# Reading the head sums on ScalarE and reordering VectorE's work in the expert loop of a two-layer mixture-of-experts kernel

## The edit

VectorE no longer reads the head sums from PSUM. ScalarE reads them twice, as absolute value (aq) and as they are (qs), after it has made the next tile's pre-activation and its tanh; TensorE waits for these two reads, and not for VectorE, before it writes to that part of PSUM again. ScalarE also adds the small constant to exp(-ig) (eige), so that one VectorE operation, max(aq + eps, eige), gives the normaliser with the constant in it. VectorE makes the first half of the next tile's activation ahead of the normaliser and the second half after cc; c2 = cc * cc and c2v = var * c2 become ccv = var * cc and c2v = ccv * cc. VectorE's small operations from the head sums to c2ve go from eight to six.

```diff
--- before.py
+++ after.py
@@ -53,7 +53,7 @@
 IB = ON + CH
 REC = IB + NH
 
-K, CELL_QK = 7, 5
+K = 5
 R2I, R2G, R2H, R2Y = 12, 2, 3, 4
 N2 = LNT[1]
 GATE, UP, DOWN, REC2 = 0, I, 2 * I, 2 * I + CH * D
@@ -218,12 +218,14 @@
         nig0 = sb("nig0", [P, HV, NH])
         nig = sb("nig", [P, HV, NH])
         eig = sb("eig", [P, HV, NH])
-        negqk = sb("negqk", [P, HV, NH])
         nrm = sb("nrm", [P, HV, NH])
-        nrm6 = sb("nrm6", [P, HV, NH])
         rn = sb("rn", [P, HV, NH])
         cc = sb("cc", [P, HV, NH])
-        c2 = sb("c2", [P, HV, NH])
+        aq = sb("aq", [P, HV, NH])
+        qs = sb("qs", [P, HV, NH])
+        eige = sb("eige", [P, HV, NH])
+        ccv = sb("ccv", [P, HV, NH])
+        celleps = sb("celleps", [P, 1])
         var = sb("var", [P, HV * NH])
         c2v = sb("c2v", [P, HV, NH])
         c2ve = sb("c2ve", [P, HV, NH])
@@ -279,6 +281,7 @@
             "conv_psum", "v_psum", "z_psum", "kqca_psum", "ig_psum", "qk_psum", "vT_tile_psum"))
         s_pre, s_thc, s_cask, s_thz, s_eig = (sem(n) for n in (
             "pre_ready", "tanh_conv", "skip_ready", "tanh_z", "exp_ig"))
+        s_qks = sem("qk_read")
         s_nig0, s_nig, s_cell, s_sq, s_var, s_c2ve, s_rh, s_ss = (sem(n) for n in (
             "nig0_ready", "nig_ready", "cell_step", "squares_ready", "var_ready", "c2ve_ready", "rstd_h", "scale_ready"))
         s_ca, s_prod, s_zz, s_vs, s_h1, s_hs = (sem(n) for n in (
@@ -510,6 +513,7 @@
                                  pattern=[[-1, P]], channel_multiplier=1))
             g.memset(picked[:], 0.0)
             g.memset(neghalf[:], -0.5)
+            g.memset(celleps[:], CELL_EPS)
             g.memset(zrow[:], 0.0).then_inc(s_fid, 1)
             done(g.memset(blockmask[:], 1.0))
             select(blockmask[:], [[-QB, NB]], 0, 1)
@@ -762,6 +766,8 @@
                     act.wait_ge(s_nig, s + 1)
                     at_least(act, s_cell, K * (s - 1) + 1)
                     a.activation(eig[:, 0:halves(s)], nig[:, 0:halves(s)], ACT.Exp).then_inc(s_eig, 1)
+                    act.wait_ge(s_eig, 2 * s + 1)
+                    a.activation(eige[:, 0:halves(s)], eig[:, 0:halves(s)], ACT.Identity, bias=celleps[:, 0:1]).then_inc(s_eig, 1)
                 if active1(1):
                     j = s + 1
                     b, r = j % 2, j % RB
@@ -773,6 +779,12 @@
                                      bias=rbuf[:, r, CB + c:CB + c + 1]).then_inc(s_pre, 1)
                     act.wait_ge(s_pre, CH * j + CH)
                     a.activation(first(thc[:, b], j), first(pre[:, b], j), ACT.Tanh, scale=0.5).then_inc(s_thc, 1)
+                if active1(0):
+                    n = halves(s)
+                    act.wait_ge(s_qk, s + 1)
+                    at_least(act, s_cell, K * s)
+                    a.activation(aq[:, 0:n], QK[1 - s % 2][:, 0:n], ACT.Abs).then_inc(s_qks, 1)
+                    a.activation(qs[:, 0:n], QK[1 - s % 2][:, 0:n], ACT.Copy).then_inc(s_qks, 1)
                 if active1(-2):
                     at_least(act, s_scat[0][(s - 2) % RY], scattered(s - 2 - RY))
                 if active1(2):
@@ -1005,7 +1017,7 @@
                     ins.then_inc(s_a, 1)
                     pe.wait_ge(s_yx, s + 1)
                     at_least(pe, s_h1, s - 1)
-                    at_least(pe, s_cell, K * (s - 1) + CELL_QK)
+                    at_least(pe, s_qks, 2 * s)
                     for h in range(halves(s)):
                         ins = t.matmul(VP[b][:, h, 0:I + NH], xin(s)[:, h * P:(h + 1) * P],
                                        rbuf[:, r, WV:WV + I + NH], start=True, stop=False, skip_group_check=True)
@@ -1347,37 +1359,34 @@
                     v.scalar_tensor_tensor(nig0[:, 0:n], IG[b][:, 0:n], -1.0, rbuf[:, r, IB:IB + NH].unsqueeze(1).to_broadcast([P, n, NH]),
                                            ALU.mult, ALU.subtract).then_inc(s_nig0, 1)
                     dve.wait_ge(s_nig0, s + 1)
-                    at_least(dve, s_eig, s)
+                    at_least(dve, s_eig, 2 * s)
                     v.tensor_scalar(nig[:, 0:n], nig0[:, 0:n], EXP_MAX, None, ALU.min).then_inc(s_nig, 1)
                     dve.wait_ge(s_sq, s + 1)
                     v.tensor_reduce(var[:, 0:n * NH], sq[:, 0:n, :].rearrange("p h t -> p (h t)").rearrange("p (k d) -> p k d", d=DH), AXX, ALU.add)\
                         .then_inc(s_var, 1)
-                    dve.wait_ge(s_qk, s + 1)
-                    dve.wait_ge(s_eig, s + 1)
-                    v.scalar_tensor_tensor(negqk[:, 0:n], QK[nb][:, 0:n], -1.0, eig[:, 0:n], ALU.mult, ALU.max).then_inc(s_cell, 1)
-                    dve.wait_ge(s_cell, base + 1)
-                    v.tensor_tensor(nrm[:, 0:n], negqk[:, 0:n], QK[nb][:, 0:n], ALU.max).then_inc(s_cell, 1)
-                    dve.wait_ge(s_cell, base + 2)
-                    v.tensor_scalar(nrm6[:, 0:n], nrm[:, 0:n], CELL_EPS, None, ALU.add).then_inc(s_cell, 1)
-                    dve.wait_ge(s_cell, base + 3)
-                    v.reciprocal(rn[:, 0:n], nrm6[:, 0:n]).then_inc(s_cell, 1)
-                    dve.wait_ge(s_cell, base + 4)
-                    v.tensor_tensor(cc[:, 0:n], QK[nb][:, 0:n], rn[:, 0:n], ALU.mult).then_inc(s_cell, 1)
-                    dve.wait_ge(s_cell, base + CELL_QK)
-                    v.tensor_tensor(c2[:, 0:n], cc[:, 0:n], cc[:, 0:n], ALU.mult).then_inc(s_cell, 1)
+                    dve.wait_ge(s_eig, 2 * s + 2)
                 if ahead:
                     dve.wait_ge(s_thc, s + 2)
                     at_least(dve, s_ig, s)
                     at_least(dve, s_cask, s)
                     ca_chunk(nb, 0, halves(s + 1) * P)
                 if up:
-                    dve.wait_ge(s_cell, base + 6)
-                    dve.wait_ge(s_var, s + 1)
-                    v.tensor_tensor(c2v[:, 0:n], var[:, 0:n * NH].rearrange("p (h k) -> p h k", h=n), c2[:, 0:n], ALU.mult).then_inc(s_cell, 1)
+                    dve.wait_ge(s_qks, 2 * s + 1)
+                    v.scalar_tensor_tensor(nrm[:, 0:n], aq[:, 0:n], CELL_EPS, eige[:, 0:n], ALU.add, ALU.max).then_inc(s_cell, 1)
+                    dve.wait_ge(s_cell, base + 1)
+                    v.reciprocal(rn[:, 0:n], nrm[:, 0:n]).then_inc(s_cell, 1)
+                    dve.wait_ge(s_cell, base + 2)
+                    dve.wait_ge(s_qks, 2 * s + 2)
+                    v.tensor_tensor(cc[:, 0:n], qs[:, 0:n], rn[:, 0:n], ALU.mult).then_inc(s_cell, 1)
                 if ahead:
                     ca_chunk(nb, 1, halves(s + 1) * P)
                 if up:
-                    dve.wait_ge(s_cell, base + 7)
+                    dve.wait_ge(s_cell, base + 3)
+                    dve.wait_ge(s_var, s + 1)
+                    v.tensor_tensor(ccv[:, 0:n], var[:, 0:n * NH].rearrange("p (h k) -> p h k", h=n), cc[:, 0:n], ALU.mult).then_inc(s_cell, 1)
+                    dve.wait_ge(s_cell, base + 4)
+                    v.tensor_tensor(c2v[:, 0:n], ccv[:, 0:n], cc[:, 0:n], ALU.mult).then_inc(s_cell, 1)
+                    dve.wait_ge(s_cell, base + 5)
                     v.tensor_scalar(c2ve[:, 0:n], c2v[:, 0:n], EPS, None, ALU.add).then_inc(s_c2ve, 1)
                 if back:
                     dve.wait_ge(s_vt, s)
```

## The computation

```python
conv_act = conv * sigmoid(conv)                 # conv = x_m * conv_w + conv_b
q, k, v = headwise(conv_act, q_w), headwise(conv_act, k_w), headwise(x_m, v_w)
ig = concatenate([q, k, v]) @ ig_w + ig_b
qk = sum(qh * kh, -1) * DH ** (-0.5)            # one number per row and head, 4 heads
normalizer = maximum(abs(qk), exp(-ig))
h = (qk / (normalizer + CELL_EPS))[..., None] * vh
var = mean(square(h - mean(h)), -1)
hn = (h - mean(h)) * rsqrt(var + LN_EPS) * on_w
hs = (hn + skip_w * conv_act) * silu(z)
out = x + hs @ w_down
```

## Where the time went without the edit

| | |
|---|---|
| time, median of 3 runs | 395.47 us (393.66 to 396.83) |
| profiled execution, own time | 395.25 us |
| its span | 393.5 us |
| PE busy | 316.8 us (81%) |
| DVE busy | 263.0 us (67%) |
| POOL busy | 213.0 us (54%) |
| ACT busy | 168.4 us (43%) |
| granted TensorE clock from 158.68 to 225 us | 0.90 |

### Profiler output for the unedited kernel

The page is one execution under the profiler, slowest core; times in us unless marked ns, Lnnn a source line. Parts: engine busy times, 40 slices in busy tenths (PEclk is TensorE's granted clock), DMA queues, the critical chain, the costliest instruction groups (busy, mean ns, idle before and its releaser), DMA issues.

```text
span 393.5 us, 6611 instructions
## 1 busy us (share of the span) xinstructions
PE 316.8 (81%) x1789; PEld 241.5 (61%) x1789; DVE 263.0 (67%) x876; ACT 168.4 (43%) x482; POOL 213.0 (54%) x242
## 2 busy tenths in 40 slices
PE   0929977999988798888797877876998899999920
PEld 0829853877877677777687864353554557666610
DVE  4768991688866787767776882774875565554506
ACT  3706942465454454454444640152121135656510
POOL 4999617347766576664575544150566403555530
PEclk9999999999999999999967895998999999999975
DMA  5399978022432223332234411500111221222134
GB/s 134 136 322 279 116 109 298 17 94 97 150 124 101 101 96 105 141 121 94 92 116 145 156 34 35 199 0 2 34 46 44 60 61 36 79 77 82 42 104 192
DMA packets 32884, 41.99 MB, mean 107 GB/s; under 512 B 9040, under 2 KB 24080, under 8 KB 32720
## 3 DMA queue, kind: packets, MB, share of 16 engines
q1 hardware_dynamic: 28400, 32.59, 28.7%
q0 software_dynamic: 4256, 8.74, 7.6%
q10 hardware_dynamic: 192, 0.23, 0.2%
HBM read 15.90 MB, written 10.32 MB: 67 GB/s over the span
## 4 chain that ended last, share of the span: by engine, by line
issue 32%; PE 26%; POOL 13%; DVE 12%; DMA 7%; ACT 5%; another core or an unknown queue 4%; SPq 0%; POOLq 0%; DVEq 0%; ACTq 0%
PE psum L990 8%; POOL yrows L654 7%; PE psum L1037 5%; PE psum L1010 5%; PE psum L1015 3%; DMA xrows<-xn 2%; PE psum L1031 2%; POOL headsum L530 2%; DVE x L1405 2%; DVE wraw L1394 2%; PE psum L1047 2%; DMA x<-in_L_attn_hidden_states 1%; DMA blocks<-yrows 1%; POOL centre L531 1%
## 5 line engine op out<-in xcount | busy, mean ns | idle before, releaser
L620 POOL TENSOR_TENSOR rh<-c2ve,neghalf 128x8 f32<-128x8 f32 (+1 forms) x23 | 34.1, 1482 | 48.7 <-DVE c2ve L1381 46.1
L595 POOL DMA_INDIRECT xg<-xrows,gidx x39 | 40.5, 1039 | 20.7 <-issue 11.3
L654 POOL DMA_INDIRECT yrows<-yx,blocks x31 | 29.7, 957 | 37.5 <-ACT yx L834 32.9
L606 POOL DMA_INDIRECT yrows<-yx,sidx x39 | 39.4, 1010 | 11.7 <-issue 9.0
L990 PE MATMUL psum<-yx,blocks 128*128 128x256 f32 (+1 forms) x184 | 45.2, 371 | 0.5 <-ACT yx L785 0.5
L990 PE MATMUL psum<-wraw,blocks 128*128 128x256 f32 (+1 forms) x92 | 23.1, 377 | 17.3 <-DVE wraw L1394 16.7
L990 PEld LDWEIGHTS psum<-yx,blocks 128*128 128x128 f32 x184 | 30.9, 202 | 2.3 <-ACT yx L785 0.7
L1073 PE MATMUL psum<-x1T,rec 128*128 128x512 f32 x64 | 29.9, 601 | 2.9 <-DVE wraw L1422 2.9
L1117 PE MATMUL psum<-rec,yx 128*128 x62 | 32.0, 597 | 0.0
L990 PEld LDWEIGHTS psum<-wraw,blocks 128*128 128x128 f32 x92 | 15.3, 201 | 24.8 <-issue 23.0
L1405 DVE SCALAR_TENSOR_TENSOR x<-blocks,wh,x 128x128 f32<-128x128 f32 x56 | 16.1, 353 | 18.2 <-DMA blocks<-yrows 17.9
(11 more groups left out here) (221 smaller groups left out, 811.1 us busy)
## 6 DMA issues: line engine op xcount, KB each, us to landing
blocks<-rec SPq DMA_DIRECT2D x23, 523.0 KB
blocks<-yrows SPq DMA_DIRECT2D x7, 512.0 KB, 5.3
blocks<-wd SPq DMA_DIRECT2D x23, 128.0 KB
wraw<-in_L_attn_w_up SPq DMA_DIRECT2D x1, 2048.0 KB, 18.1
blocks<-xslots SPq DMA_DIRECT2D x31, 64.5 KB
xslots<-zrow SPq DMA_DIRECT2D x1, 1984.0 KB, 19.7
x<-in_L_attn_hidden_states SPq DMA_DIRECT2D x4, 256.0 KB, 5.2
rec<-in_L_ffn_w_gate SPq DMA_DIRECT2D x1, 1024.0 KB, 16.8
```

The lines of the kernel that those rows point to most:

```text
L595: g.indirect_dma_start(xg[:, b, h, :], None, xrows, bass.IndirectOffsetOnAxis(ap=gidx[0][:, unit(j) + h:unit(j) + h + 1], axis=0)).then_in ...
L606: g.indirect_dma_start(yrows[0], bass.IndirectOffsetOnAxis(ap=sidx[0][:, unit(j) + h:unit(j) + h + 1], axis=0), yx[:, (j + 2) % RY, 0, h * ...
L620: g.tensor_tensor(rh[:, 0:n], c2ve[:, 0:n], neghalf[:, 0:n * NH].rearrange("p (h k) -> p h k", h=n), ALU.pow).then_inc(s_rh, 1)
L654: g.indirect_dma_start(yrows[1], bass.IndirectOffsetOnAxis(ap=xin2[:, j % R2I, D:D + 1].bitcast(U32), axis=0), yb2[:, j % R2Y, :], None).t ...
```

## On the chip

The kernel now needs 1.3% more time.

| | before | after |
|---|---|---|
| time, median of 39 runs each | 396.69 us | 399.48 us |
| ratio after/before, 95% interval | | 1.0129 (1.0107 to 1.0151) |
| profiled execution, own time and span | 395.25, 393.5 us | 400.21, 398.3 us |

The kernel became slower by 1.3%; 390.5 us had been forecast.

The account below looks back on a forecast made before the run. Two loops bound a tile: breaking the first alone would gain about 0.7 us, some 16 us in 23 tiles, but the second then binds, shortened 0.2 us a tile, 4.6 us. Forecast 390.5 us, 385 to 395.5 with 8 chances in 10.

Parts of the forecast that it names:

- the head sums' arrival: First loop, tile shown: VectorE stands idle 1.64 us until the head sums are there at 161.00.
- the sum: Second loop, line 1357 to c2ve: 2.08 us becomes about 1.65 us, plus some 0.25 us on ScalarE.
- a gain of 0.2 us a tile: Second loop shortened by about 0.2 us a tile, 4.6 us over 23 tiles; more where its waits leave slack.
- The loop that binds: Second loop: head sums, c2ve, GpSimd's power (1.68 us), ss, scaled values (0.68 us), transposes ahead of the next head sums.
- The first half of the next activation: First loop, VectorE: no longer waits for the head sums, so starts near 160.4 instead of 162.15.
- TensorE's wait for it: First loop: TensorE's waits before the next KQ projection, 15.8 us over the loop; the change breaks this loop.
- ScalarE's price: Second loop: absolute value on ScalarE goes in front, 0.20 us and a hand-over, some 0.25 us.
- The danger that was named: ScalarE's queue: three more small activations and the head-sum wait delay the next inputs' copy 0.2 us a tile; about 400 us.

## Afterwards

### Why the prediction was wrong

**The main cause.** The kernel became 1.3% slower (a median of 399.5 us) where 390.5 us had been forecast. The change trades a path that runs beside ScalarE's tanh for one that runs behind it. In the kernel before, VectorE could start the normaliser as soon as TensorE's head sums were there, at best 1.0 us after TensorE began them, and it was done with it at 2.2 us, with the next tile's tanh done beside it at 1.6 us; a big tile then took 7.1 us. In the changed kernel VectorE waits for that tanh first (23.6 us in 21 tiles), the tanh ends at 1.93 us, and ScalarE reads the head sums only behind its pre-activation and tanh, 1.83 us after their start at the earliest in the middle of the loop. No big tile in the middle of the loop gets under 7.8 us. With the gathers of rows left out of both kernels the head sums come early (0.99 to 1.04 us in the kernel before), and the difference stands alone: a big tile 7.08 us before and 7.81 after, a small one 4.7 to 5.0 and 5.5, and 373.9 against 389.7 us in all. In the full kernels head sums that come late hide much of it. VectorE's order is enough for the loss: with it alone in the kernel before, gathers and all, the kernel took 393.5 and 394.5 us against a median of 388.4 us, 1.4% more.

**Where the head sums' arrival was taken for fixed.** The arrival of the head sums is the time from TensorE's first matmul of them to the first operation that reads them. The prediction read one tile, in which they came 2.46 us after their start, and counted every tile so. That is the step that failed. With it went the new wait for the tanh, 1.18 us in the tile shown, for which the sum has no price: it costs nothing beside late head sums, and up to 0.7 us a tile beside early ones. In the same profile, of fifteen big tiles the arrival was 1.0 to 1.1 us in two, 1.5 in four and 2.4 to 2.5 in nine. A big tile of before mostly takes about 6.1 us and the arrival: 7.15 us with 1.06, 7.57 with 1.46, 8.56 with 2.46. The changed kernel takes 7.81 us up to an arrival of 1.83, so it loses up to some 0.7 us with early arrivals and gains only beyond about 1.7.

**Where the gain was right.** For late arrivals the sum held: with 2.4 to 2.5 us a big tile of the changed kernel took 8.1 to 8.3 us in the middle of the loop, where one of before took 8.56. The forecast was a gain of 0.2 us a tile, and it was 0.24 to 0.47. The loop that binds was not the one named, though: the prediction followed c2ve through GpSimd's power and the scaled values back to TensorE. What TensorE waited for was nearer: VectorE's h1, the two operations right behind c2ve, without which the next tile's values may not be written. In the changed kernel that matmul started 1.06 or 1.07 us behind the start of c2ve, with c2ve early or late, and in the kernel before 1.04 or 1.05 us behind it. The first half of the next activation was forecast at 1.86 us behind the head sums' start and came at 2.02; TensorE's wait for it fell from 15.8 to 5.7 us. But in the profiled pair later arrivals of 3.16 and 3.84 us in two tiles of the changed kernel (8.8 and 9.5 us), whose cause no run shows, and the floor of 7.8 us ate this up: 15 tiles took 121.5 us before and 121.4 after.

**Where ScalarE's price was set too low.** The way through ScalarE was charged 0.25 us: one operation of 0.20 and a hand-over. The operation was even shorter, 0.16 to 0.18 us. What it costs is its place in an in-order queue. Behind the tanh, the head sums wait until 1.83 us. Ahead of it, the tanh waits: with the reads put first in ScalarE's queue and the normaliser first in VectorE's, the next activation started at 2.7 us even with an arrival of 1.02, and big tiles behind the first took 7.81 us and more; the kernel took 3.7% longer than before, though its granted clock was also lower, 0.92 to 0.94 against 0.96. And VectorE's order does the same harm by itself: with the reads left on VectorE and only the activation moved ahead, big tiles took 7.82 us.

One more place in that queue was priced for the copy behind it, but not for the tanh. The operation that adds the constant (eige, 0.30 us) stands ahead of the pre-activation and the tanh, and in the changed kernel the tanh ends at 1.93 us, in the kernel before at 1.59. So the next activation starts at 2.02 us, where it started at 1.62 with the reads left on VectorE, and c2ve comes at 3.60 and 3.61: what VectorE's two operations less give back, this operation takes. No run put it behind the tanh; by these rows that would be worth some 0.3 us a tile with early head sums, an estimate.

**The danger that was named.** The prediction feared that ScalarE's copy of the next inputs would come late, and priced that at about 400 us. The time came out near that, but by chance; the copy was not late: in the changed kernel without gathers it starts 2.25 us behind the head sums' start in most of the middle tiles, as in the kernel before without them. ScalarE's tables were no cost either: the read as absolute value takes 0.16 to 0.18 us right behind the tanh. The Trainium skill ("ScalarE: Activation LUTs", Table sets) says that cheap functions such as abs and copy are in every table set; the trace agrees, with no load in these rows.

**How much of the 1.3% is shown.** The floor of 7.8 us and its price with early arrivals are shown, and that VectorE's order alone gives the floor. The reads on ScalarE behind the tanh with VectorE's old order were not run. How often arrivals were early in the timed runs of before is not shown either: there is one profile of that kernel, and its arrivals were mostly late. That the timed runs had more early ones is inferred from the 1.3%. Of the 4.8 us between the two profiled spans, 0.9 us lies in the first tile and 1.2 us in the small ones, in most of which the head sums of the kernel before came early (0.5 to 1.0 us); the fifteen other big tiles took the same time, and 2.4 us lie behind the loop, nearly all in the second layer, which the change doesn't touch.

### What to carry to other kernels

Before work is moved ahead in an engine's in-order queue, ask what that work waits for and what the engine did in that wait before: an idle gap that is there only in some tiles is used in the others. A wait that varies between tiles (here 1.0 to 2.5 us) has to be priced by its whole distribution, with the floor that the new order sets beside it. An operation moved to an idle engine costs its place in that engine's queue, not its 0.2 us.

### What the runs showed of the hardware

A completion of TensorE can reach the reader well behind the matmul's end in the profile. The same eight matmuls of 128x4 were read 0.99 us after their start in one tile and 2.47 us after it in another of the same kernel, with TensorE's own starts spaced alike. The Trainium skill ("Perfetto Trace Analysis", Tensor Engine Instruction) says that TensorE's end time is computed, and that the semaphore update goes out when PSUM has acknowledged the write; the trace agrees that the end is no measure of the arrival, with 1.5 us, in one tile of the kernel before, between a modelled end at 159.49 and the read at 161.00.

Late arrivals went with an indirect transfer issued by GpSimd some 0.5 us behind the head sums' start. With gathers there (the kernel before) or scatters (the kernel before with GpSimd's gathers issued ahead of its scatters) they were 1.4 to 2.5 us in nearly all big tiles; one with scatters there had 1.02 us. With GpSimd free of indirect transfers in that stretch, in the kernel before without gathers, they were 0.99 to 1.04 us in all big tiles from the second on. Leaving the gathers out also took their traffic away, so whether the issue or the traffic makes the completions late stays open. What leaving them out gave is shown: 373.9 us against 384.8 to 389.5 us for the full kernel before beside it.
